# Gram product in three fp32r passes instead of one fp32 matmul, with its operands split by ScalarE and VectorE

**Profile.** How to read it: one execution, slowest core, us unless ns; L and a number is a source line. 1 busy time by engine, 2 the same in 40 slices (tenths; PEclk the granted TensorE clock), 3 DMA queues, 4 the chain that set the end, 5 groups by cost and what they waited for, 6 DMA issues and landing times.

```text
span 1287.3 us, 20780 instructions
## 1 busy us (share of the span) xinstructions
PE 1244.2 (97%) x5296; PEld 996.3 (77%) x5296; DVE 1032.8 (80%) x2726; ACT 1046.2 (81%) x3523; POOL 984.4 (76%) x871
## 2 busy tenths in 40 slices
PE   0899999999999999999999999999999999999999
PEld 0678777878787887787788787778878778778877
DVE  3789999999728999999945899999992799999970
ACT  2689989999738999999946999899992899999991
POOL 7678888889718888888853888888882688888570
PEclk9899999999999999999999999999999999999999
DMA  5622222222211222222212122222220222222100
GB/s 168 208 76 73 72 68 52 57 57 70 71 42 33 74 73 74 74 73 72 66 16 68 41 56 58 72 71 74 73 74 6 69 74 73 70 60 51 43 1 1
DMA packets 158519, 83.80 MB, mean 65 GB/s; under 512 B 121727, under 2 KB 126911, under 8 KB 158144
## 3 DMA queue, kind: packets, MB, share of 16 engines
q1 hardware_dynamic: 148160, 79.84, 21.8%
q0 software_dynamic: 10240, 2.64, 2.4%
HBM read 75.85 MB, written 3.94 MB: 62 GB/s over the span
## 4 chain that ended last, share of the span: by engine, by line
PE 88%; POOL 3%; DMA 2%; SPq 2%; issue 2%; DVE 2%; ACT 1%; DVEq 0%; POOLq 0%
PE y_ps L430 21%; PE y_ps L434 21%; PE y_ps L431 21%; PE gram_ps L443 5%; PE y_ps L451 4%; PE x_ps L421 4%; PE x_ps L418 4%; PE x_ps L419 4%; POOL rows L360 2%; PE pair_ps L451 1%; POOL sums L378 1%; PE y_ps L471 1%; DVE sums L673 1%; ACT sums L561 1%; DMA rows<-in_tables,idx 1%
## 5 line engine op out<-in xcount | busy, mean ns | idle before, releaser
L561 ACT ACTIVATE sums<-y_ps,x0t 128x128 f32<-128x128 f32 x3072 | 868.2, 412 | 36.1 <-PE y_ps L434 30.1
L378 POOL TENSOR_TENSOR sums<-sums 128x512 f32<-128x512 f32 x512 | 665.9, 1301 | 209.1 <-ACT sums L561 186.5
L673 DVE SCALAR_TENSOR_TENSOR sums<-y_ps,x0t,sums 128x128 f32<-128x128 f32 x2048 | 574.6, 343 | 105.2 <-PE y_ps L434 56.4
L430 PE MATMUL y_ps<-k_hi,x_hi 128*128 128x512 f32 x1280 | 541.2, 423 | 4.9 <-ACT sums L561 3.8
L434 PE MATMUL y_ps<-k_hi,x_lo 128*128 128x512 f32 x1280 | 505.9, 395 | 0.0
L431 PE MATMUL y_ps<-k_lo,x_hi 128*128 128x512 f32 x1280 | 505.1, 395 | 0.0
L360 POOL DMA_INDIRECT rows<-in_tables,idx x320 | 311.4, 973 | 58.8 <-issue 52.9
L430 PEld LDWEIGHTS y_ps<-k_hi,x_hi 128*128 128x128 f32 x1280 | 241.7, 189 | 76.3 <-DVE sums L673 8.2
L431 PEld LDWEIGHTS y_ps<-k_lo,x_hi 128*128 128x128 f32 x1280 | 242.1, 189 | 58.0
L434 PEld LDWEIGHTS y_ps<-k_hi,x_lo 128*128 128x128 f32 x1280 | 241.2, 188 | 56.4 <-DVE x_lo L658 0.4
L545 ACT ACTIVATE pair_hi<-pair_ps 120x512 fp32r<-120x512 f32 x217 | 133.1, 613 | 82.2 <-DVE pair_ps L636 80.7
(11 more groups left out here) (49 smaller groups left out, 409.8 us busy)
## 6 DMA issues: line engine op xcount, KB each, us to landing
pair_hi<-x_rows SPq DMA_DIRECT2D x224, 240.0 KB
xa<-x_rows SPq DMA_DIRECT2D x32, 240.0 KB
rows<-in_tables,idx POOLq DMA_INDIRECT x320
blocks<-x0t SPq DMA_DIRECT2D x256, 10.0 KB
x_rows<-rows SPq DMA_DIRECT2D x192, 20.0 KB, 1.7
gram<-in_k_t SPq DMA_DIRECT2D x1, 2560.0 KB, 11.1
k_sb<-in_k_t SPq DMA_DIRECT2D x1, 2560.0 KB
xq<-x_rows SPq DMA_DIRECT2D x128, 16.0 KB
```

The costliest lines, as they stand in the source:

```text
L378: nc.gpsimd.tensor_tensor(total, total, more, ALU.add).then_inc(terms_added, 1)
L430: nc.tensor.matmul(ps[:, :], x1_hi[:, g % 2, n], k1_hi[:, k], start=True, stop=False)
L561: ins = nc.scalar.activation(term(j, place(s), r), y[:, o], ACT.Copy, scale=x0t[:, g % 2, j, m:m + 1])
L673: ins = nc.vector.scalar_tensor_tensor(term(j, 0, r), y[:, o], x0t[:, g % 2, j, m:m + 1], term(j, 0, r), ALU.mult, ALU.add)
```

**Old kernel.**

| | us |
|---|---|
| measured, median of 3 runs (1290.62 to 1291.53) | 1291.45 |
| the profiled execution, its own time | 1289.06 |
| span in its profile | 1287.3 |
| PE busy | 1244.2 (97%) |
| PE weight loads busy (beside PE) | 996.3 (77%) |
| DVE busy | 1032.8 (80%) |
| ACT busy | 1046.2 (81%) |
| POOL busy | 984.4 (76%) |
| ACT, 3072 weighting instructions of 128x128 | 868.2 |
| ACT, 128 copies of the Gram product out of its bank | 64.7 |
| PE, 256 Gram instructions of 128x328 | 91.5 |
| DVE, 128 sums of a tile (128x128 out of 128x1024) | 155.0 |

**Reference program.**

```python
# B = 1024, M = 40 fields, D = 16, three layers of 128 outputs, all fp32
e = jnp.stack([tbl_0[ids[:, 0]], ..., tbl_39[ids[:, 39]]], axis=1)      # (B, M, D)
x = e
outputs = []
for k in (k0, k1, k2):                                                  # k: (128, H, M)
    x = jnp.einsum('bhd,bmd,ohm->bod', x, e, k)
    outputs.append(jnp.sum(x, axis=-1))
z = jnp.concatenate(outputs, axis=1)
h = jnp.concatenate([z, dense_ctx], axis=1)                             # (B, 384 + 16)
h = jnp.maximum(h @ W_top1 + b_top1, 0.0)                               # 512
h = jnp.maximum(h @ W_top2 + b_top2, 0.0)                               # 256
y = h @ W_top3
```

**Modification.** The Gram product becomes three fp32r matmuls (high of x2 by high and by low of the blocks, low of x2 by high of the blocks). For that x2 is summed into the free columns of the Gram's own bank, ScalarE rounds it to its high part, and VectorE subtracts that for the low part. x0t is split in the same way, once per group, from a copy that ScalarE puts in the bank of the pair products; both parts go to the block matrix in the same 8 DMAs per group. The block matrix is twice as large and is zeroed by VectorE rather than GpSimd. The order of the takers within a tile changes (still 6 and 4 of 10), the terms that GpSimd adds share three places instead of four, and nearly all slots move.

```diff
@@ -53,7 +53,7 @@
-KINDS = "AVPVPPPVPV"
+KINDS = "AVPPVPPVPV"
 SLOTS = KINDS * NT
 NY = len(SLOTS)
 VEC = [s for s in range(NY) if SLOTS[s] == "V"]
@@ -67,6 +67,7 @@
 NSUM = 2
 NA = KINDS.count("P") - 1
+NTERM = NA - 1
 def place(s):
@@ -75,7 +76,7 @@
     if KINDS[c] == "A":
         return 0
     n = KINDS[:c].count("P")
-    return 1 if n == 0 else NSUM + n - 1
+    return 1 if n == 0 else NSUM + (n - 1) % NTERM
 YB = 4
@@ -83,22 +84,24 @@
 XA_SLOT = 0
 X0T_SLOT = 27
-PAIR_SLOTS = [1, 3, 9, 13, 17, 19, 21]
-HI_SLOTS = [2, 6, 10, 16, 18, 20, 22]
-LO_SLOTS = [3, 7, 11, 17, 19, 21, 23]
-P_SLOTS = [8, 13, 18, 22, 23, 26, 27]
-X1_SLOT_SCA, X1_SLOT_VEC, Z0_SLOT_VEC = 30, 33, 37
-
-SUM_AT = 3
+PAIR_SLOTS = [1, 4, 9, 11, 14, 19, 21]
+HI_SLOTS = [3, 6, 10, 13, 16, 20, 23]
+LO_SLOTS = [4, 7, 11, 14, 17, 21, 24]
+P_SLOTS = [7, 12, 18, 19, 22, 25, 28]
+X1_SLOT_SCA, X1_SLOT_VEC, Z0_SLOT_VEC = 30, 31, 37
+
+SUM_AT = 4
 GRAM_AT = 4
-KEEP_AT = 8
+KEEP_AT = 3
+X2_HI_AT, X2_LO_AT = 6, 9
+X0T_HI_SLOT, X0T_LO_SLOT = 28, 34
 LOOKUPS = [2, 4, 4]
-Z2_SLOT = 21
-H1_SLOTS = [22, 23, 24, 25]
-H2_SLOTS = [29, 30]
-OUT_SLOT = 34
+Z2_SLOT = 17
+H1_SLOTS = [18, 19, 20, 21]
+H2_SLOTS = [26, 27]
+OUT_SLOT = 31
 NH1, NH2 = H1 // 128, H2 // 128
@@ -175,9 +178,11 @@
         x1_hi, x1_lo = sb("x1_hi", [O, 2, GN], f32r), sb("x1_lo", [O, 2, GN], f32r)
         x0t = sb("x0t", [128, 2, NT, 64])
-        sums = sb("sums", [128, 2, NSUM + NA, MC // 2, O, 2])
-        x2 = sb("x2", [128, 2, O])
-        blocks = sb("blocks", [128, 2, NT, TB, M1])
+        sums = sb("sums", [128, 2, NSUM + NTERM, MC // 2, O, 2])
+
+        x0t_parts = sb("x0t_parts", [128, 2, NT, M], f32r)
+        x2_hi, x2_lo = sb("x2_hi", [128, 2, O], f32r), sb("x2_lo", [128, 2, O], f32r)
+        blocks = sb("blocks", [128, 2, 2 * NT, TB, M1], f32r)
         gram = sb("gram", [O, M1, QB])
         z0 = sb("z0", [O, B])
@@ -196,6 +201,11 @@
         pair_ps = bank("pair_ps")
         x1_ps = bank("x1_ps")
         gram_ps = bank("gram_ps")
+
+
+        x2 = gram_ps[:, TB * M1:TB * M1 + O]
+
+        x0t_ps = pair_ps[:, 0:NT * M].rearrange("n (j m) -> n j m", j=NT)
@@ -225,6 +235,8 @@
         taken_vec, taken_sca = sem("taken_vec"), sem("taken_sca")
         terms_added = sem("terms_added")
         x2_summed = sem("x2_summed")
+        x2_hi_ready, x2_lo_ready = sem("x2_hi_ready"), sem("x2_lo_ready")
+        x0t_placed, x0t_hi_ready, x0t_lo_ready = sem("x0t_placed"), sem("x0t_hi_ready"), sem("x0t_lo_ready")
         gram_made, gram_kept = sem("gram_made"), sem("gram_kept")
         STORES = LP + WRAP // LM
@@ -283,12 +295,15 @@
             def load_blocks(g):
-                sp.wait_ge(x0t_ready, g + 1)
+                sp.wait_ge(x0t_hi_ready, g + 1)
+                sp.wait_ge(x0t_lo_ready, g + 1)
                 if g > 1:
                     sp.wait_ge(gram_made, (g - 1) * NT)
                 for b in range(TB):
                     n = slice(b * D, (b + 1) * D)
-                    sp.dma_start(blocks[n, g % 2, :, b, 0:M], x0t[n, g % 2, :, 0:M]).then_inc(blocks_loaded[g % 2], 16)
+                    sp.dma_start(blocks[n, g % 2, :, b, 0:M].bitcast(f32),
+                                 x0t_parts[n].rearrange("n e j m -> n (e j) m").bitcast(f32)
+                                 ).then_inc(blocks_loaded[g % 2], 16)
             def store_rows(g):
                 sp.wait_ge(gathered[g % 2], dmas(g, LM))
@@ -389,15 +404,6 @@
                 wait_idx(g)
                 for k in range(LM):
                     gather(g, k)
-
-            nc.gpsimd.memset(blocks[:, :, :, :, :].rearrange("n e j b m -> n (e j b m)"), 0.0
-                             ).then_inc(blocks_zeroed, 1)
-            pool.wait_ge(small_loaded, 16)
-            pool.wait_ge(blocks_zeroed, 1)
-            for e in range(2):
-                nc.gpsimd.tensor_copy(blocks[:, e, :, :, M:M1],
-                                      mask[:, :].unsqueeze(1).unsqueeze(3).to_broadcast([128, NT, TB, 1])
-                                      ).then_inc(blocks_set, 1)
             set_idx(2)
             wait_idx(2)
             for k in range(LOOKUPS[0]):
@@ -439,9 +445,13 @@
                     pe.wait_ge(blocks_loaded[g % 2], dmas(g, TB))
                 if k > 0:
                     pe.wait_ge(gram_kept, k)
-                pe.wait_ge(x2_summed, k + 1)
-                nc.tensor.matmul(gram_ps[:, 0:TB * M1], x2[:, j % 2], blocks[:, g % 2, j].rearrange("n b m -> n (b m)"),
-                                 start=True, stop=True).then_inc(gram_made, 1)
+                pe.wait_ge(x2_hi_ready, k + 1)
+                pe.wait_ge(x2_lo_ready, k + 1)
+                ps = gram_ps[:, 0:TB * M1]
+                hi, lo = (blocks[:, g % 2, e * NT + j].rearrange("n b m -> n (b m)") for e in range(2))
+                nc.tensor.matmul(ps, x2_hi[:, j % 2], hi, start=True, stop=False)
+                nc.tensor.matmul(ps, x2_hi[:, j % 2], lo, start=False, stop=False)
+                nc.tensor.matmul(ps, x2_lo[:, j % 2], hi, start=False, stop=True).then_inc(gram_made, 1)
             def third_layer(q):
                 wait_bank(("z2", q, 0))
@@ -555,11 +565,29 @@
                 y = bank_of(("y", g, s))
                 if s == min(slots_of("P", j) + slots_of("A", j)) and g * NT + j > 1:
                     act.wait_ge(x2_summed, g * NT + j - 1)
+                n = KINDS[:c].count("P")
+                if KINDS[c] == "P" and n > NTERM:
+                    act.wait_ge(terms_added, (g * NT + j) * NA + n - NTERM)
                 act.wait_ge(made, PLACE["y", g, s] + 1)
                 for r in range(MC):
                     o, m = slice(r * O, (r + 1) * O), c * MC + r
                     ins = nc.scalar.activation(term(j, place(s), r), y[:, o], ACT.Copy, scale=x0t[:, g % 2, j, m:m + 1])
                 ins.then_inc(taken_sca, 1)
+
+            def round_x0t(g):
+                act.wait_ge(x0t_ready, g + 1)
+                if g > 0:
+                    act.wait_ge(pair_lo_ready, g * NP + NP)
+                    act.wait_ge(blocks_loaded[(g - 1) % 2], dmas(g - 1, TB))
+                nc.scalar.activation(x0t_ps, x0t[:, g % 2, :, 0:M], ACT.Copy).then_inc(x0t_placed, 1)
+                nc.scalar.activation(x0t_parts[:, 0], x0t[:, g % 2, :, 0:M], ACT.Copy).then_inc(x0t_hi_ready, 1)
+
+            def round_x2(g, j):
+                k = g * NT + j
+                act.wait_ge(x2_summed, k + 1)
+                if k > 1:
+                    act.wait_ge(gram_made, k - 1)
+                nc.scalar.activation(x2_hi[:, j % 2], x2, ACT.Copy).then_inc(x2_hi_ready, 1)
             def keep_gram(g, j):
                 act.wait_ge(gram_made, g * NT + j + 1)
@@ -593,6 +621,10 @@
                         keep_xa(g + 1)
                     if g + 1 < NG and s in HI_SLOTS:
                         round_pair(g + 1, HI_SLOTS.index(s))
+                    if c == X2_HI_AT and j > 0:
+                        round_x2(g, j - 1)
+                    elif c == X2_HI_AT and g > 0:
+                        round_x2(g - 1, NT - 1)
                     if c == KEEP_AT:
                         if j > 1:
                             keep_gram(g, j - 2)
@@ -600,6 +632,8 @@
                             keep_gram(g - 1, j + 2)
                     if g + 1 < NG and s == X1_SLOT_SCA:
                         round_x1(g + 1)
+                    if g + 1 < NG and s == X0T_HI_SLOT:
+                        round_x0t(g + 1)
                     for what in top_after(g, s):
                         take_top(*what)
@@ -611,9 +645,11 @@
             for c in range(NP):
                 round_pair(0, c)
             round_x1(0)
+            round_x0t(0)
             for g in range(NG):
                 group(g)
             keep_gram(NG - 1, 2)
+            round_x2(NG - 1, NT - 1)
             keep_gram(NG - 1, 3)
             act.wait_ge(late_loaded, 7 * 16)
             take_top("z2", NQ - 1, 0)
@@ -629,6 +665,8 @@
                 if c == 0:
                     dve.wait_ge(xa_kept, g + 1)
                 dve.wait_ge(rot_loaded[c], g * 16 + 16)
+                if g > 0 and c == 0:
+                    dve.wait_ge(x0t_lo_ready, g)
                 if g > 1 or (g == 1 and c > 0):
                     dve.wait_ge(pair_lo_ready, g * NP + c)
                 elif g == 0 and c >= YB:
@@ -678,10 +716,22 @@
                 k = g * NT + j
                 wait_taken(dve, ("y", g, slots_of("V", j)[-1]))
                 dve.wait_ge(terms_added, k * NA + NA)
-                if k > 1:
-                    dve.wait_ge(gram_made, k - 1)
-                nc.vector.tensor_reduce(x2[:, j % 2], sums[:, j % 2, 0:NSUM].rearrange("n s h o r -> n o (s h) r"),
+                if k > 0:
+                    dve.wait_ge(x2_lo_ready, k)
+                    dve.wait_ge(gram_kept, k)
+                nc.vector.tensor_reduce(x2, sums[:, j % 2, 0:NSUM].rearrange("n s h o r -> n o (s h) r"),
                                         AX.XY, ALU.add).then_inc(x2_summed, 1)
+
```

(27 more changed lines are left out.)

**Outcome.** Change in run time: -0.88%.

The kernel after took 1280.35 us (median of 4 runs, 1277.97 to 1282.43) against 1291.49 us for the kernel before in the same comparison: ratio 0.9912, 95% interval 0.9899 to 0.9924, so 11.1 us faster. The profiled executions took 1280.65 us after and 1289.06 us before.

What follows compares the result with a forecast made beforehand. TensorE, busy for 40.00 of 40 us between top layers, was taken to bound the kernel. Saving 9 to 13 us on Gram products, minus 2 us for new waits, plus about 1 us at the end, gave 1281.5 us, range 1276 to 1291.

Steps and rivals of the forecast that it cites:

- The price of a short pass: On TensorE, an fp32r pass of 328 columns costs 0.15 to 0.16 us, so three cost 0.45 to 0.48 us.
- weight loads hide: On TensorE, a load recorded at 0.19 us should hide behind a short pass; one not hidden cost only 0.11 us.
- The room on the other engines: Per group of 35 us, ScalarE gains some 1.7 us and VectorE about 1.3 us; it fits, with little room.
- 2 us for new waits: Taken back from the saving, as engines have little room and the Gram's bank also chains copy, sum and rounding.
- the 0.9 us that I had expected to save there: At the end, the Gram product's wait for its copy, put at about 1 us, goes.
- The forecast's 9 to 13 us: Saving on TensorE from three fp32r passes per Gram product: 0.07 to 0.10 us a tile, 128 times.
- The rival: On TensorE, loads of 0.19 us pace short passes, three cost 0.57 us: 1296 us; chance of slower 0.14.

**Why the prediction was right.**

A chunk is a product of TensorE in one of four rotating PSUM banks, and its taker, ScalarE or VectorE, gives the bank back; the slot is the chunk's place, 0 to 39, in a group. A chunk is called late when its bank comes back late: its second pass then starts 0.32 to 0.34 us after its first in place of 0.23 us. Gains in us are ratios times 1291.5 us, unless two times are set against each other.

- **Main cause.** The kernel became 11.1 us faster (1291.49 to 1280.35 us) because TensorE, which sets the pace (busy for 40.00 of 40 us between top layers), does a Gram product in 0.45 us instead of 0.55 us, 128 times. With the product alone put back to one fp32 matmul and all the rest of the change kept, the kernel took 1291.86 us, the time of before.
- **The price of a short pass was right.** From passes of 512 columns I had 0.15 to 0.16 us for one of 328; they start 0.15 us apart, and 12.8 us is the saving by the starts.
- **That weight loads hide was right.** The loads are recorded at 0.19 us, longer than the distance of 0.15 us between the passes, and don't pace them. The step was taken from one load in the open at the start, where it cost 0.11 us. The Trainium skill (TensorE: Matmul & The Clock Gate, "LDWEIGHTS (loading the stationary operand)") gives the number of columns over 1.2 as the nanoseconds of a load, so an estimate of 107 ns for 128 columns. The trace agrees with it by the 0.11 us in the open, and not with the recorded 0.19 us.
- **The room on the other engines was right as a sum.** ScalarE went from 35.67 to 37.45 us busy in 40, VectorE from 36.70 to 38.06; the forecast was 1.7 and 1.3 us more per 35 us. But I took back only 2 us for new waits. Splitting x2 costs about 4.5 us: with x2 summed straight into its high tile, its low part left out and still three passes, the kernel took 1275.90 us against 1280.36 us. That run removed ScalarE's rounding, VectorE's subtraction and the chain through the Gram's bank together. With them went 30 late chunks at slot 12 (3.1 us), one in nearly every group: in the timeline ScalarE rounds x2 just before the chunk of slot 8, whose bank slot 12 needs. With them went also a wait of 1.6 us for the low part of x2 at the end, which had taken the place of the 0.9 us that I had expected to save there.
- **A term was missing: the order of takers and slots.** The prediction gave it no price. The new order alone, with the fp32 product, took 1284.25 us, ratio 0.9950, 6.5 us faster; 3.3 us of that are three waits of TensorE before the third layer that are gone. And the passes need it: three short passes in the old order gained 4.3 us (1287.33 us) instead of 12.8, because TensorE then found banks not given back by VectorE (18.9 us of waits of the weight loads in place of 7.6). With both, but no splitting, it was 1274.59 us.
- **How the parts add up**: the order 6.5 us (0.9950), the passes in that order 9.2 us (0.9950 to 0.9879), the splitting minus 4.3 us (0.9879 to 0.9912), together 11.4 us. Each step is known to about 3 us, by the intervals. The forecast's 9 to 13 us, minus 2, plus 1 came to the same time with one gain and part of one loss left out, so it is in part luck that the centre was so near.
- **The rival fell.** Passes paced by the recorded length of their loads would have cost 0.57 us a product and a slower kernel; they cost 0.45.

What stays open: TensorE waits for the first load of the block matrix for 3.7 us in place of 1.4 in the profiled execution. Only part of that is a later load: the first Gram product starts at 69.7 us in place of 68.0 (at 68.9 in a second trace of the kernel after). With the same doubled load, but x2 not split, it starts at 69.3 us after a wait of 2.2 us; no run halved the load's bytes alone. Why 30 chunks at slot 11 are late with the short passes in the new order, split or not, stays open as well, beyond that VectorE gives that bank back.

**What to carry to other kernels.**

Price a shorter pass by the distance between starts, not by recorded durations, and then ask at once which engine has to give back the banks earlier: here the same 12.8 us was worth 4.3 us in the old order and 9.2 us in the new one. When the engines that take the results are busy for over 90% of a stretch, as ScalarE and VectorE are here after the change, count work added to a taker by the slots where it falls; a rounding of x2, recorded at 0.28 us, before one bank is given back goes with a late chunk once in each group, while the splitting of x0t, at slots 28 and 34, cost nothing that showed. To test a change made of several parts, put the parts back singly and in pairs, as the parts here didn't add up one by one.
